# Batch 1's expert sum in two banks, its last four units by column halves

## What was changed

Batch 1's sum lies in two banks: columns 0 to 255 in one (`ST[0]`), columns 256 to 511 in the other (`Y`). Its residual, its biases and its first twelve units are each added by two matmuls of 256 columns. The last four units are added for the columns of half 0 first, then for those of half 1, and the copy, transposes, statistics, deviation, scaling and store of half 0 are placed beside the second half's products. For both batches the variance and its power are now taken for each half, ScalarE scales half 0 and VectorE half 1, and the shift for ScalarE is a stage of its own.

```diff
+LATE = 4
@@ plan
-        put(out, "experts_out", U)
+        if out is not None:
+            put(out, "experts_out", U)
...
-        expert(HU + u, s + 27 + 2 * u, weigh, weigh + 1, s + 41 + 2 * u)
+        expert(HU + u, s + 27 + 2 * u, weigh, weigh + 1, s + 41 + 2 * u if u < HU - LATE else None)
...
     def finish(b, slots):
-        for slot, name, *args in zip(slots, ("copy_y", "copy_y", "tokens_out", "tokens_out", "second_stats", "second_stats",
-                                             "second_deviation", "second_scaled", "second_scaled", "store", "store"),
-                                     (0, 1, 0, 1, 0, 1, None, 0, 1, 0, 1)):
-            put(slot, name, b, *(x for x in args if x is not None))
+        for slot, name in zip(slots, ("copy_y", "tokens_out", "second_stats", "second_deviation", "second_scaled", "store")):
+            for half in range(2):
+                put(slot[half], name, b, half)
+        put(max(slots[3]), "second_shift", b)
 
     y = s + 35
-    finish(0, (y, y, y + 2, y + 2, y + 4, y + 5, y + 5, y + 8, y + 8, y + 9, y + 9))
+    finish(0, ((y, y), (y + 2, y + 2), (y + 4, y + 5), (y + 5, y + 5), (y + 8, y + 8), (y + 9, y + 9)))
     f = s + 72
-    finish(1, (f, f, f, f + 3, f + 1, f + 3, f + 5, f + 7, f + 2, f + 5, f + 8))
+    for u in range(HU - LATE, HU):
+        put(f - 2, "experts_half", HU + u, 0)
+    for u in range(HU - LATE, HU):
+        put(f - 1 + (u >= HU - LATE // 2), "experts_half", HU + u, 1)
+    finish(1, ((f - 1, f + 1), (f - 1, f + 1), (f, f + 2), (f, f + 2), (f + 3, f + 3), (f + 4, f + 4)))
@@ banks
+        def y_half(b, half):
+            at = slice(half * T // 2, (half + 1) * T // 2)
+            return (ST[0] if b and half == 0 else Y)[:, at]
@@ SyncE, store
-                sp.wait_ge((out_done, out_act_done)[half], b + 1)
+                sp.wait_ge((out_act_done, out_done)[half], b + 1)
@@ GpSimd
-            def second_deviation(b):
-                deviation(1, (mv2_done, b + 1), rstd2_done)
+            def second_deviation(b, half):
+                deviation(1, (mv2_done, 2 * b + half + 1), rstd2_done, slice(2 * half, 2 * half + 2))
@@ TensorE, residual
-                nc.tensor.matmul(y_bank(b)[1], ident_r[:, :], y1h[:, b, :], start=True, stop=False)
-                nc.tensor.matmul(y_bank(b)[1], ident_r[:, :], y1l[:, b, :], start=False, stop=False)
+                if b == 0:
+                    ...
+                    return
+                pe.wait_ge(y_copied, 2)
+                for half in range(2):
+                    at = slice(half * T // 2, (half + 1) * T // 2)
+                    nc.tensor.matmul(y_half(b, half), ident_r[:, :], y1h[:, b, at], start=True, stop=False)
+                    nc.tensor.matmul(y_half(b, half), ident_r[:, :], y1l[:, b, at], start=False, stop=False)
@@ TensorE, experts_out (batch 0 as before)
+                for half in range(2):
+                    at = slice(half * T // 2, (half + 1) * T // 2)
+                    mm = nc.tensor.matmul(y_half(b, half), w2[:, C * u:C * u + C], hs[:, U % SB, at], start=False, stop=False)
+                mm.then_inc(w2_done, 1)
+            def experts_half(U, half):
+                b, u = divmod(U, HU)
+                pe.wait_ge(hs_done, U + 1)
+                at = slice(half * T // 2, (half + 1) * T // 2)
+                nc.tensor.matmul(y_half(b, half), w2[:, C * u:C * u + C], hs[:, U % SB, at], start=False,
+                                 stop=(u == HU - 1)).then_inc((y_first_done, w2_done)[half], 1)
@@ ScalarE
             def copy_y(b, half):
-                act.wait_ge(w2_done, HU * (b + 1))
+                if b and half == 0:
+                    act.wait_ge(y_first_done, LATE)
+                else:
+                    act.wait_ge(w2_done, HU * (b + 1))
...
             def second_scaled(b, half):
-                if half == 1:
+                if half == 0:
@@ VectorE
             def second_stats(b, half):
                 dve.wait_ge(yT_done, 2 * b + half + 1)
-                statistics(1, last_tiles(half), mv2_done, range(2 * half, 2 * half + 2))
+                ...
+                at = slice(2 * half, 2 * half + 2)
+                V.tensor_scalar(ve[:, 1, at], mv[:, 1, at, 1], EPS, None, ALU.add).then_inc(mv2_done, 1)
+            def second_shift(b):
+                dve.wait_ge(rstd2_done, 2 * b + 1)
+                V.scalar_tensor_tensor(shift[:, :], mv[:, 1, 0:NT // 2, 0], -1.0, rstd[:, 1, 0:NT // 2],
+                                       ALU.mult, ALU.mult).then_inc(shift_done, 1)
             def second_scaled(b, half):
-                if half == 1:
+                if half == 0:
                     return
-                dve.wait_ge(rstd2_done, b + 1)
+                dve.wait_ge(rstd2_done, 2 * b + 2)
...
-                scaled(1, last_tiles(0), out_sb, out_done, range(NT // 2))
+                scaled(1, last_tiles(1), out_sb, out_done, range(NT // 2, NT))
```

More of the change, by code:

```diff
@@ L382, in moe_attention_kernel @@
         w2_done = sem("w2_done")
+        y_first_done = sem("y_first_done")
         y_copied = sem("y_copied")
@@ L413, in turn_bank @@
             return (M, ST[1] if b == B - 1 else M)[half]
-        def y_bank(b):
             return (("Y", Y), ("ST0", ST[0]))[b]
+        def y_half(b, half):
+            at = slice(half * T // 2, (half + 1) * T // 2)
+            return (ST[0] if b and half == 0 else Y)[:, at]
         def mix_bank(b):
@@ L652, in split_low, with deviation @@
                 G.tensor_tensor(w1l[:, at], w1[:, at], w1h[:, at].bitcast(F32), ALU.subtract).then_inc(w_low_done, 1)
-            def deviation(n, ready, done):
+            def deviation(n, ready, done, tiles=slice(0, NT)):
                 pool.wait_ge(*ready)
-                G.tensor_tensor(rstd[:, n, :], ve[:, n, :], minus_half[:, :], ALU.pow).then_inc(done, 1)
+                G.tensor_tensor(rstd[:, n, tiles], ve[:, n, tiles], minus_half[:, tiles], ALU.pow).then_inc(done, 1)
             def first_deviation(b):
                 deviation(0, (mv1_done, b + 1), rstd1_done)
-            def second_deviation(b):
-                deviation(1, (mv2_done, b + 1), rstd2_done)
+            def second_deviation(b, half):
+                deviation(1, (mv2_done, 2 * b + half + 1), rstd2_done, slice(2 * half, 2 * half + 2))
             def first_scaled(b, half):
@@ L887, in residual @@
                     pe.wait_ge(exp_done, SLOT_ATTEND - 2)
-                nc.tensor.matmul(y_bank(b)[1], ident_r[:, :], y1h[:, b, :], start=True, stop=False)
-                nc.tensor.matmul(y_bank(b)[1], ident_r[:, :], y1l[:, b, :], start=False, stop=False)
+                if b == 0:
+                    nc.tensor.matmul(Y, ident_r[:, :], y1h[:, b, :], start=True, stop=False)
+                    nc.tensor.matmul(Y, ident_r[:, :], y1l[:, b, :], start=False, stop=False)
+                    return
[4 more added lines that the diff above has]
+                    nc.tensor.matmul(y_half(b, half), ident_r[:, :], y1l[:, b, at], start=False, stop=False)
             def experts_out(U):
@@ L894, in experts_out @@
                 pe.wait_ge(hs_done, U + 1)
-                nc.tensor.matmul(y_bank(b)[1], w2[:, C * u:C * u + C], hs[:, U % SB, :], start=False,
-                                 stop=(u == HU - 1)).then_inc(w2_done, 1)
+                if b == 0:
+                    nc.tensor.matmul(Y, w2[:, C * u:C * u + C], hs[:, U % SB, :], start=False,
+                                     stop=(u == HU - 1)).then_inc(w2_done, 1)
+                    return
+                for half in range(2):
[8 more added lines that the diff above has]
+                                 stop=(u == HU - 1)).then_inc((y_first_done, w2_done)[half], 1)
             def biases_out(b):
@@ L900, in biases_out @@
                 pe.wait_ge(scT_copied, b + 1)
-                nc.tensor.matmul(y_bank(b)[1], packed[0:E, B2:B2 + C], scT[:, b, :], start=False, stop=False)
+                for half in range(2):
+                    at = slice(half * T // 2, (half + 1) * T // 2)
+                    mm = nc.tensor.matmul(y_half(b, half), packed[0:E, B2:B2 + C], scT[:, b, at], start=False, stop=False)
             def tokens_out(b, half):
@@ L907, in tokens_out @@
                 if b:
-                    pe.wait_ge((out_done, out_act_done)[half], b)
+                    pe.wait_ge((out_act_done, out_done)[half], b)
                 for i in range(2 * half, 2 * half + 2):
@@ L916, in _ @@
                       "weights_T": weights_T, "hidden": hidden, "residual": residual,
-                      "experts_out": experts_out, "biases_out": biases_out, "tokens_out": tokens_out}
+                      "experts_out": experts_out, "experts_half": experts_half, "biases_out": biases_out, "tokens_out": tokens_out}
             def keep_warm(bank):
@@ L1065, in copy_y @@
             def copy_y(b, half):
-                act.wait_ge(w2_done, HU * (b + 1))
+                if b and half == 0:
```

(31 more changed lines are left out.)

## What the kernel has to compute

```python
def reference(x, ...):            # x: (16, 512, 128) f32, one layer
    x = layernorm(x + attention(x))      # 16 heads of 8, causal by reversed chunks of 64
    # mixture of experts: E = 8, hidden 256, top 2
    probs = softmax(x @ Wg)
    top_vals, top_idx = top_k(probs, 2);  top_vals /= sum(top_vals)
    scores, mask = scatter(top_vals, top_idx)
    h = relu((x * mask[e]) @ W1[e] + b1[e])          # every expert e
    y = h @ W2[e] + b2[e]
    return layernorm(x + sum_e scores[e] * y)
```

## Baseline

| | |
|---|---|
| median of 3 runs | 177.3 us (176.75 to 179.66) |
| the profiled execution's own time | 178.22 us |
| its span, slowest core | 176.5 us (cores: 172.5 to 176.5) |
| PE busy | 153.7 us, 87% |
| DVE busy | 110.5 us, 63% |
| ACT busy | 103.6 us, 59% |
| POOL busy | 56.2 us, 32% |
| mean granted TensorE clock, slowest core | 0.969 |

### One profiled run, no edit

One profiled execution on the slowest core, in us unless ns is written; L12 is line 12 of the kernel. 1 busy time (PEld: TensorE's weight loads), 2 busy tenths in 40 slices (PEclk: granted clock), 3 DMA queues, 4 the chain that ended last, 5 costly groups with the idle time before them and its releaser, 6 DMA issues.

```text
span 176.5 us, 2837 instructions; the slowest of 8 cores (172.5 to 176.5 us)
## 1 busy us (share of the span) xinstructions
PE 153.7 (87%) x855; PEld 98.9 (56%) x855; DVE 110.5 (63%) x428; ACT 103.6 (59%) x203; POOL 56.2 (32%) x107
## 2 busy tenths in 40 slices
PE   6669895999989999688995879999999999999950
PEld 5457784666655656646564256357656564656410
DVE  5679885878788979485992160544754528644131
ACT  8699677767688766634766477414564544544111
POOL 7589344423448565130446031100300002000002
PEclk9999997899999999999999699999999999999995
DMA  1660674889607330000000001454000035620001
GB/s 39 147 138 18 199 219 113 296 217 256 164 20 172 137 95 0 0 0 4 0 2 0 4 0 44 160 162 119 0 0 0 4 121 173 171 75 0 0 0 59
DMA packets 8415, 14.69 MB, mean 83 GB/s; under 512 B 1456, under 2 KB 2736, under 8 KB 8144
## 3 DMA queue, kind: packets, MB, share of 16 engines
q1 hardware_dynamic: 8400, 14.51, 29.1%
HBM read 10.51 MB, written 3.70 MB: 81 GB/s over the span
## 4 chain that ended last, share of the span: by engine, by line
PE 49%; issue 17%; DVE 9%; SPq 6%; ACT 6%; POOL 5%; DMA 4%; POOLq 1%; ACTq 0%
PE ps L790 9%; PE ps L775 9%; PE ps L895 8%; PE ps L878 7%; PE ps L746 6%; DVE ps L1170 3%; DMA stacks<-y1l 3%; SPq L504 2%; ACT queries L1013 2%; SPq L496 2%; ACT probs L1023 1%; PE ps L813 1%; PE ps L851 1%; PE ps L831 1%; DMA bias_in<-packed_in 1%
## 5 line engine op out<-in xcount | busy, mean ns | idle before, releaser
L1170 DVE CUSTOM_DVE_ANT_0 ps<-ps,neg 128x512 f32<-128x512 f32 (+3 forms) x128 | 59.4, 520 | 12.8 <-PE ps L746 12.6
L1023 ACT ACTIVATE probs<-ps 128x512 f32<-128x512 f32 (+1 forms) x96 | 45.8, 526 | 20.1 <-PE ps L775 19.9
L775 PE MATMUL ps<-queries,k_head 128*128 128x512 f32 (+3 forms) x128 | 38.9, 353 | 2.8 <-ACT queries L1013 2.8
L621 POOL TENSOR_SCALAR_AFFINE_SELECT probs<-probs 128x128 f32<-128x128 f32 x64 | 24.7, 407 | 47.6 <-ACT probs L1023 39.3
L746 PE MATMUL ps<-k_head,queries 128*128 128x512 f32 (+3 forms) x128 | 37.6, 337 | 1.4 <-ACT k_head L1102 1.4
L1063 ACT ACTIVATE hs<-ps,packed 128x512 f32<-128x512 f32 x32 | 22.0, 687 | 24.8 <-PE ps L878 24.6
L1279 DVE TENSOR_TENSOR hs<-hs,sbc 128x512 f32<-128x512 f32 x32 | 21.3, 688 | 22.7 <-ACT hs L1063 15.5
L775 PEld LDWEIGHTS ps<-queries,k_head 128*128 128x128 f32 x128 | 24.5, 195 | 17.6 <-ACT probs L1023 10.6
L895 PE MATMUL ps<-hs,w 128*128 128x512 f32 x64 | 31.9, 595 | 0.0
L790 PE MATMUL ps<-probs,v_aug 128*32 128x512 f32 (+3 forms) x256 | 24.1, 458 | 0.4 <-POOL probs L621 0.4
L746 PEld LDWEIGHTS ps<-k_head,queries 128*128 128x128 f32 x128 | 22.5, 194 | 3.0 <-DVE queries L1159 1.8
(11 more groups left out here) (130 smaller groups left out, 161.7 us busy)
## 6 DMA issues: line engine op xcount, KB each, us to landing
sbc<-shares SPq DMA_DIRECT2D x16, 256.0 KB, 3.4
stacks<-y1h SPq DMA_DIRECT2D x8, 256.0 KB, 3.4
k_head<-stacks SPq DMA_DIRECT2D x24, 48.0 KB
queries<-stacks SPq DMA_DIRECT2D x6, 192.0 KB, 3.1
stacks<-y1l SPq DMA_DIRECT2D x4, 256.0 KB, 4.3
sbc<-w_in SPq DMA_DIRECT2D x1, 1024.0 KB, 9.5
w<-w_in SPq DMA_DIRECT2D x1, 1024.0 KB, 6.6
wqk<-wqk_in SPq DMA_DIRECT2D x4, 128.0 KB, 3.7
```

The lines of the kernel that those rows point to most:

```text
L621: G.affine_select(out=v, in_=v, compare_op=ALU.is_ge, fill=0.0, base=0, pattern=pattern, channel_multiplier=-1).then_inc(causal, 1)
L775: mm = nc.tensor.matmul(score_bank(n)[:, at:at + T - P * i], k_head[:, GH * g + j, P * i:P * i + P], queries[:, NG * b + g, P * i:T], star ...
L1023: A(probs[:, gg % 2, j, at:at + width], score_bank(n)[:, 0:width], ACT.Exp).then_inc(exp_done, 1)
L1170: ins = V.tensor_tensor_reduce(scores, scores, neg[:, T - P * (i + 1):T], 1.0, MASKED, ALU.add, ALU.max, smax[:, GH * g + j, i:i + 1])
```

## Forecast, written ahead of the run

TensorE was taken to bound batch 1's expert products up to the end of their sum, with a serial tail behind. Narrow matmuls cost 1.1 us, the tail gains 0.8 us: 0.3 us more, 177.6 us; range 176.5 to 178.7 us.

## Measured

New time over old: 0.9922, so faster.

| | before | after |
|---|---|---|
| median | 177.25 us (24 runs) | 175.72 us (24 runs) |
| ratio | | 0.9922, 95% interval 0.9903 to 0.9940 |
| profiled execution's own time | 178.22 us | 175.93 us |
| its span, slowest core (all cores) | 176.5 us (172.5 to 176.5) | 174.2 us (171.6 to 174.2) |
| last `hidden` matmul starts, mean of eight cores | 160.6 us | 160.8 us |

The account below looks back on a forecast made before the run.

Parts of the forecast that it names:

- the 64 narrow instructions: Batch 1's sum on TensorE: 256-column matmuls cost about 0.018 us more each, 1.1 us in all, all on the path.
- the power itself, 1.01 us, stays on the path: Serial tail behind batch 1's sum: the power was taken to stay on the path at 1.01 us.
- The copy, transposes and statistics of half 0 beside the last products, less its transposes inside the sum: Tail of batch 1: half 0's work runs beside TensorE's last products; 0.70 us gained, 0.36 us given back.
- the lead behind the sum: Behind batch 1's sum: half 1's statistics began 0.70 us after half 0's, and that lead goes.
- the later end of the sum: End of batch 1's sum: half 0's transposes, half of 0.71 us, now stand in it, giving 0.36 us back.
- VectorE for the last half, without the shift: Last scaling in the tail: VectorE scales half 1 straight from mean and deviation, about 0.2 us less, an estimate.
- The store queue: End of the tail: both store issues stood in one queue; with the first store gone earlier, 0.25 us less.
- the sum of terms: Whole change: 1.1 us paid by TensorE less 0.8 us gained in the tail, 0.3 us more.
- The strongest way to a slower end: Narrow matmuls: unhidden weight loads add 0.08 us each, 5 us for 64, time 181.5 us; chance of slower 0.04.
- the stated range: Whole kernel: time expected from 176.5 to 178.7 us, with chance 0.95 of lying within 2%.
- the case named in the prediction where narrow instructions cost nothing: Batch 1's sum: if the narrow instructions cost nothing more, the kernel's time is 176.5 us; no chance of its own given.
- the other terms of the tail: Tail gains besides the power: lead 0.70 us less 0.36 us for transposes, scaling 0.2 us, stores 0.25 us; together 0.8 us.

## Afterwards

### Why the prediction was wrong

The kernel became 1.4 us faster (ratio 0.9922, interval 0.9903 to 0.9940), where 0.3 us slower was forecast. The gain lies in the tail, the time from the start of the last `hidden` matmul to the end of the span: it took a core 13.60 us before and 12.28 us after, 1.32 us less, and the core started that matmul no earlier (160.6 us before, 160.8 us after, means of eight cores). The main cause is that the closing layer norm of batch 1 is done by halves: half 0's copy, transposes and statistics left the path behind the sum, and the half that stayed has a power of two columns, a scaling that needs no shift, and a store of its own behind one that was issued earlier. With the norm in halves but all of it behind the sum the tail was 0.70 us shorter, with half 0 moved ahead but the norm's steps as before 0.30 us, with both 1.32 us. The products in narrow pieces, which were to eat this up, cost little: about 0.2 us, and perhaps nothing.

**The step that failed: the 64 narrow instructions were to cost 1.1 us more.** The price came from one row of early projections, four f32 instructions of 256 columns in 1.08 us, or 0.233 us from start to start, against 0.215 us per 256 columns in wide ones. But the wide ones were taken in the middle of a stream and the narrow ones from a group of four whose first weight load started only 0.05 us ahead of its matmul. In the changed kernel four narrow instructions take 1.13 us behind a pause and 1.02 to 1.03 us in the stream, where the weight load runs 0.22 us ahead; the two wide ones that they replace took 1.12 and 1.02 us in the same two places. In the stream narrow instructions start every 0.217 us. With nothing changed but the products of both batches cut in two, twice as many as the change cuts, the kernel took 1.0022 times as long (0.9996 to 1.0048), where the price would have given 1.012; 28 narrow instructions took 6.21 us and the 14 wide ones 6.17 us. Half of that run's ratio makes about 0.2 us for the change (0 to 0.4 by the interval), an estimate. The Trainium skill, "TensorE: Matmul & The Clock Gate", section "Back-to-back issue gap", gives an isolated matmul's gap at the higher clock as its columns divided by 2.4 GHz plus 2.5 ns. By the 2.5 ns alone 14 more starts would add 0.035 us, an estimate by that page, and the measured difference is 0.04 us. The whole gap of 256 columns would be 0.11 us by it, an estimate too, and there the rows decide: these f32 instructions start 0.217 us apart.

**A second step, "the power itself, 1.01 us, stays on the path".** This counts the power on GpSimd as unchanged, but the diff shows that the power of half 1 has two columns for four, and it took 0.70 us. With four columns put back into that one instruction it took 1.01 us and the tail was 0.30 us longer (12.58 against 12.28 us). That run's time did not resolve so little: its ratio was 0.9975 (0.9947 to 1.0003).

**What held in the tail, by size.** The copy, transposes and statistics of half 0 beside the last products, less its transposes inside the sum, were put at 0.34 us: the last power starts 0.40 us earlier. Its two parts were both taken too large, the lead behind the sum at 0.70 us for 0.66, the later end of the sum at 0.36 us for 0.26, so that the errors in part cancel. VectorE for the last half, without the shift, was put at 0.2 us: from the power's end to the last scaling's end it is 0.27 us less, and with the engines of the last scaling put back the tail was 0.31 us longer. The store queue was put at 0.25 us: from the last scaling's end to the last issue's end it is 0.65 us before and 0.36 after; this is read from the rows, and no run changes it alone. Together with the 0.31 us of the shorter power these are 1.27 of the 1.32 us.

**What the sum of terms did not show: the two parts need each other.** Half 0 moved ahead alone gave 0.30 us and the norm in halves alone 0.70 us, but together they gave 1.32 us, or 0.32 us more than the sum of both. Nearly all of that arises before the last power. With both halves behind the sum VectorE closes half 0's statistics with an addition of its own ahead of half 1's, and the last power starts 0.22 us later than before; in the full change that work of half 0 lies beside the products, and the power starts 0.40 us earlier. The order of the stores matters as well: with half 0 moved ahead, one power for all and ScalarE still scaling half 0, that half is ready last but stored first, both store issues stand behind it, and of 0.33 us of lead at the power 0.17 us is left; with the engines and stores of before it is 0.30 us.

The strongest way to a slower end, weight loads that are not hidden under narrow instructions (181.5 us), did not occur: weight loads grew from 98.9 to 106.1 us busy, while the matmuls of the eight cores were busy for 152.9 us before and 153.8 us after on the mean, and for 153.0 us with the products of both batches narrow and nothing else changed. The time lies below the stated range; the case named in the prediction where narrow instructions cost nothing, 176.5 us, was off by the shorter power (0.31 us) and by the other terms of the tail, which were taken 0.04 to 0.07 us too small each.

### What to carry to other kernels

Before a longer stream of shorter instructions is charged for, take the spacing from rows in the middle of a stream: the row of a short group whose first weight load does not run ahead includes a start that the stream hides, and it must be compared with wide instructions in the same place. In a serial tail price each instruction anew at the width that the change gives it, and follow the chain to the last store's issue, as the half that is ready last should also be the half that is stored last. When work is cut in two to overlap it, change the order and the tail's own steps together: here the one alone gave 0.3 us, the other alone 0.7 us, both 1.3 us.

### What the runs showed of the hardware

The power on GpSimd took 1.01 us for four columns and 0.69 to 0.70 us for two in the tail, so a column costs about 0.16 us (0.31 us for two). In the middle of the kernel, beside VectorE's products of two SBUF tiles, the same power of two columns took longer, as these rows of the kernel after show (timeline):

```profile
148.31 1.89 DVE L1316 TENSOR_TENSOR hs<-hs,sbc 128x512 f32<-128x512 f32 x3
148.41 1.14 POOL L666 TENSOR_TENSOR rstd<-ve,minus_half 128x2 f32<-128x2 f32 x1 [0.41 <-DVE ve L1328]
```

Here it took 1.14 us, against 0.70 us with VectorE idle. A busy VectorE is not enough to slow it: with both halves of the norm behind the sum, the first power of the tail ran from 168.39 to 169.08 us beside VectorE's statistics, which read PSUM (168.22 to 168.71 us), and took 0.69 us. No run separates what slows it in the middle of the kernel. An f32 matmul instruction of 256 columns in a stream takes 0.216 us from start to start (28 in 6.21 us, the last about 0.38 us), and a weight load of 0.19 us fits under it; the granted clock was 1.00 on every core from 150 to 160 us, before and after.
